# A two-layer graph step with nearest-neighbour search: two half tiles multiplied in the first reading, second convolution begun at row block 4

## The chip, the core and the metric

The kernel runs on one core of a Trainium2 chip. The metric is device time in microseconds (us) of one execution; smaller is better. TensorE (PE) multiplies, VectorE (DVE) and ScalarE (ACT) do elementwise work, GpSimd (POOL) does elementwise work and issues a few transfers, and SyncE (SP) issues nearly all transfers, one after the other in program order: a transfer that waits holds up every transfer behind it on SP.

## What is computed

```python
def lap_mul(A, x):                       # A: 8192 x 8192, x: 8192 x 128, fp32
    d = 1.0 / sqrt(sum(A, axis=-1))
    return d[:, None] * (A @ (d[:, None] * x))

z = leaky_relu(lap_mul(adj, x) @ W1 + b1, 0.1)
d2 = maximum(sq[:, None] + sq[None, :] - 2 * (z @ z.T), 0)   # sq: row sums of z * z
S = exp(-sqrt(d2 + 1e-10) / 2), kept for the 4 nearest of each row, else 0
out = layernorm(x + lap_mul(S + adj, x) @ W2 + b2)
```

The matrix `adj` has 256 MB, far more than the core's memory holds, and it is needed twice: for the first convolution (`adj` times x scaled by the first degrees) and for the second (by the degrees of `S + adj`, which are known for a row only when its neighbours are).

## The kernel before

`adj` is cut into 8 x 8 tiles (ii, gg) of 1024 x 1024, each brought as two halves of 2 MB (h = 0 and 1, four blocks of 128 rows of the contraction each). Four stages follow each other.

**First reading** (0 to 729 us). SP brings all 64 tiles in the order of `first_reading`, two halves in flight at most, since a half is issued only when the half before it with the same h has landed. VectorE sums every tile into row sums (`sum_tile`); when row ii is complete, `finish_row` makes its degrees and scales x into `y1`. A tile can be multiplied at once only if its `y1` part is known by then: these are the 36 tiles on and below the diagonal (`PRODUCT`: (0,0), then for each k the tiles below (k,k), then (k+1,k+1)). TensorE multiplies them in plain fp32 (`low_half`; 16 matmuls of 512 columns for a tile, and 2 more by the identity that bring back the running sum of the row). The tiles lie in a ring of four halves, so a slot is free when its tile is summed and, if it is one of the 36, multiplied. The diagonal tiles have a place of their own (`park`).

**Second reading** (729 to about 1064 us). The 28 tiles above the diagonal are read again, half by half (`high_half`), and multiplied as three fp32r passes of 8 matmuls: ACT casts the half to its upper part, VectorE makes the rest. Between them run the first layer and the squares of z. Rows are taken in the order 7, 5, 6, 4, 3, 2, 0, 1.

**Search** (1072 to 2257 us). For each of 64 row blocks t, TensorE makes 8 chunks of scores (`search`), ACT copies each out of PSUM, and VectorE finds the eight largest values (`top_values`) and their places (`top_places`). From block `LAG` = 6 on, TensorE also multiplies one half tile of the second convolution per block (`piece`, eight pieces of three matmuls, two behind each pair of chunks). SP brings it in quarters, ACT casts a piece, POOL makes its lower part, and VectorE adds a finished product to `conv2_t` (`follow`; the first eight are copied by ACT, `first_product`). The half tiles come column by column of gg, so they need the second degrees of early row groups only; `CHAINS` lists the row blocks whose degrees are finished together: (0,4), (4,8), then groups of eight. 58 half tiles are multiplied there.

**Late stage** (2257 us to the end). What is left of the second convolution is read in units of 1 MB (a quarter of a tile): 12 units of three lagged tiles, then 16 units for each of eight groups. A unit is multiplied either raw in fp32 or split in three fp32r passes (`upper_passes`, `lower_pass`); of the 12 lagged ones four are split. The four neighbours of each row are gathered, weighted and added, and the dense layer and the norm close each group.

Of the kernel before, what the change touches and what calls it, by code (L numbers as in the profile page):

```python
# [4 lines left out]
def resnorm_graph_kernel(nc, x_in, adj_in, w1_in, b1_in, w2_in, b2_in, out):  # L5
# [22 lines left out]
    LAG = HALF + 2  # L28
# [17 lines left out]
    CHAINS = [(0, HALF), (HALF, PER)] + [(g * PER, (g + 1) * PER) for g in range(1, SUPERS)]  # L46

    def piece_tile(w):
        return (w % SUPERS, 0, w // SUPERS) if w < PERIOD else (w // 2 % SUPERS, w // PERIOD, w % 2)

    def piece_product(w):
        return w if w < PERIOD else PERIOD + (w - PERIOD) // 2

    def product_starts(w):
        return w < PERIOD or w % 2 == 0

    def product_ends(w):
        return w < PERIOD or w % 2 == 1

    BESIDE = piece_product(2 * BEHIND - 1) + 1  # L60
# [17 lines left out]
    Y2_SPLIT_AT = {LAG_UNITS - 10 + 2 * j if j < LATE - 1 else LAG_UNITS - 3: j for j in SPLIT_TILES}  # L78
# [32 lines left out]
    def part_no(g, first):  # L111
        return g + 1 + (first > 0)

# [42 lines left out]

    def row_start(k):
        return sum(2 * right_of(i) for i in range(k))

    def high_tiles():  # L160
        return [(k, j) for k in range(1, SUPERS) for j in range(right_of(k))]
# [11 lines left out]
    KEPT_NO = {PRODUCT[p]: i for i, p in enumerate(KEPT)}  # L173
# [12 lines left out]
    with ctx:  # L186
# [27 lines left out]
        half_sum = at("half_sum", C, [P, HCOLS])  # L214
        lap_t, pre_z, z_sq, d_bcast = works
# [30 lines left out]

        y_stage = at("y_stage", 6 * ROWS + SB * WORD, [P, 2, HALF * F])

        def tile_half(n, h, start=0, size=HCOLS):
            if parked(n):  # L250
# [24 lines left out]
        def y2_source(gg, h):  # L275
            return x_y2[:, h * HALF * F:(h + 1) * HALF * F] if gg < 2 else y2_now[:, h, :]
# [51 lines left out]
        s_prod_half = sem("product_halves_done")  # L328
        s_y1h = sem("y1_upper_parts_ready")
# [84 lines left out]
        def _(sp):  # L414
# [14 lines left out]
            for n in range(TILES1):  # L429
                for k in range(SUPERS):  # L430
                    if n == (LAST_OF[k - 1] + 1 if k > 0 else 2):
                        sp.dma_start(y1[:, k * SB:(k + 1) * SB], x_in[:, k * SB:(k + 1) * SB]).then_inc(s_x, 16)
                ii, gg = TILE[n]
                for h in range(2):
                    free = []
                    if parked(n):
                        if ii > 0:
                            free = tile_used(TILE_NO[ii - 1, ii - 1], h)
                    elif RING_NO[n] >= SLOTS // 2:
                        free = tile_used(ring_tiles[RING_NO[n] - SLOTS // 2], h)  # L440
                    load_half(n, ii, gg, h, tile_half(n, h), free)

            for k, j in high_tiles():
                for h in range(2):
                    v = row_start(k) + j * 2 + h
                    free = tile_used(ring_tiles[v // 2 - 2], h) if v < SLOTS else [(s_prod_half, high_done(raw_before[v]))]
                    load_half(TILES1 + v // 2, down(k), down(k) + 1 + j, h, whole_slot(v), free)
# [26 lines left out]
            def store_group(g):  # L474
                sp.wait_ge(s_y2, g + 2)
# [3 lines left out]
            def next_group(g):  # L479
                sp.wait_ge(s_y2st, g * 16)  # L480
                if g <= 2:
                    sp.wait_ge(s_y2l, 2 * g)
# [7 lines left out]
            def load_quarters(w):  # L490
                ii, gg, h = piece_tile(w)
                for b in range(HALF):
                    if w > 0:
                        sp.wait_ge(s_piece, w * PIECES + (PB * (b + 1) - PIECES))
                    half = (ii * SUPERS + gg) * 2 + h
                    sp.dma_start(quarters[:, b, :], adj_in[half:half + 1, :, b * SB:(b + 1) * SB].rearrange("a p n -> p (a n)")
# [15 lines left out]
            next_group(SUPERS - 1)  # L512
# [57 lines left out]
        def _(pool):  # L570
# [23 lines left out]
            def lower_pieces(w):  # L594
                for i in range(PIECES):
                    b, at_c = i // PB, ds(i % PB * PCOLS, PCOLS)
# [14 lines left out]
            def lower_y2(gg, h):  # L611
                pool.wait_ge(s_y2h, gg * 2 + h + 1)
                nc.gpsimd.tensor_tensor(y2_l[:, h, :], y2_source(gg, h), y2_h[:, h, :].bitcast(fp32),
# [3 lines left out]
            lower_y2(0, 0)  # L617
            for w in range(2 * BEHIND):
                if w > 0 and w % PERIOD == 0:
                    lower_y2(w // PERIOD, 0)  # L620
                if w == SUPERS:
                    lower_y2(0, 1)
                lower_pieces(w)
                if w > 0 and w % PERIOD == 0:
                    lower_y2(w // PERIOD, 1)
                if w % PER == PER - 2 and w // PER + 1 < len(CHAINS) - 1:
                    scale_x(w // PER + 1)

            scale_x(SUPERS)
# [13 lines left out]
        def _(act):  # L643
# [12 lines left out]

            def pre_activation(k):
# [15 lines left out]
            def upper_half(v):  # L673
                act.wait_ge(s_tile[v % 2], (TILES1 + v // 2) * 16 + 16)
# [9 lines left out]
            for p in range(LOW - 1):  # L684
# [5 lines left out]
                if p in KEPT:  # L690
                    keep_product(p)
            upper_y(SUPERS - 1)
# [17 lines left out]
            act.wait_ge(s_prod_half, 2 * PROD2)  # L710
# [17 lines left out]
            def upper_y2(gg, h):  # L728
                if gg < 2:
                    act.wait_ge(s_y2, 3 * gg + h * (1 - gg) + 1 - gg)  # L730
                    if gg > 0:
                        act.wait_ge(s_piece, (h + 1) * SUPERS * PIECES)
                else:
                    act.wait_ge(s_y2now[h], (gg - 1) * 16)
                nc.scalar.copy(y2_h[:, h, :], y2_source(gg, h)).then_inc(s_y2h, 1)
# [16 lines left out]
            def first_product(w):  # L752
                ii = piece_tile(w)[0]
                m = piece_product(w) + PROD2
                act.wait_ge(s_piece, (w + 1) * PIECES)
# [3 lines left out]
            def search(t):  # L759
# [3 lines left out]
                for pos in range(PER // 2):  # L763
# [9 lines left out]
                    if t == LAG - 1 and q == 2:  # L773
                        upper_y2(0, 0)
                    if q == 2 and w == SUPERS - 1:
                        upper_y2(0, 1)
                    if q == 2 and w > 0 and w % PERIOD == PERIOD - 1 and w + 1 < 2 * BEHIND:
                        upper_y2(w // PERIOD + 1, 0)
                    if q == 2 and w > 0 and w % PERIOD == 0:
                        upper_y2(w // PERIOD, 1)  # L780
                    if t == HALF and q == 2:
                        distance_root(0)
                        similarity(0)
                    if g >= 0 and t % PER == 1 and q == 1:
                        distance_root(g + 1)
                    if g >= 0 and t % PER == 1 and q == 2:
                        similarity(g + 1)
                    if g >= 0 and t % PER == 2 and q == 2:
                        degree_root(g + 1)

            for t in range(BLOCKS):
                if t == HALF + 1:
                    degree_root(0)
                if 0 <= t - LAG - 1 < SUPERS:
                    first_product(t - LAG - 1)
# [40 lines left out]
            distance_root(SUPERS)  # L836
            similarity(SUPERS)
            degree_root(SUPERS)
# [20 lines left out]
        def _(dve):  # L859
# [42 lines left out]
            def add_row(k):  # L902
                dve.wait_ge(s_prod_half, high_done(row_start(k + 1) - 1))
                dve.wait_ge(s_low, KEPT_NO[down(k), down(k)] + 1)
# [8 lines left out]
            def lap(k):  # L913
                dve.wait_ge(s_dbc, k * 16 + 16)
                if k == 0:
                    dve.wait_ge(s_low, len(KEPT))
# [73 lines left out]
            dve.wait_ge(s_prod_half, 2 * PROD2)  # L990
# [69 lines left out]
            for t in range(BLOCKS):  # L1060
                g, r, w = t // PER - 1, t % PER, t - LAG
                if t == 0:
# [455 lines left out]
```

## Time and profile before

| | |
|---|---|
| three timed runs | 2754.16, 2745.98, 2751.3 us; median 2751.3 us |
| profiled execution | 2746.8 us, of which the span of the trace is 2745.0 us |
| granted TensorE clock, mean | 0.984 of 2.4 GHz |
| busy: PE, DVE, ACT, POOL | 93%, 83%, 47%, 33% of the span |
| moved by DMA | 701.9 MB, mean 256 GB/s |
| chain that ended last | PE 63%, DVE 4%, ACT 1% of the span |

The busy shares are means over four stages with different limits, so the stages have to be read apart: the windows and the chain of waits give that. A matmul's end is modelled in the trace, so lengths of matmul groups are taken here from start to start. An fp32 matmul shows as two records.

### The profile page before, as it was taken

How to read it: one execution, taken by the hardware profiler on the slowest of the kernel's cores; microseconds unless marked ns; L12 is line 12 of the kernel's file. 1: busy time of each engine (PE TensorE's matmuls, PEld its weight loads, DVE VectorE, ACT ScalarE, POOL GpSimd, SP SyncE). 2: the span in 40 equal slices, each digit the busy share in tenths (PEclk: the TensorE clock that was granted, in tenths of full speed). 3: DMA queues.
4: the chain of work that ended last, by engine and by line, in shares of the span. 5: the costliest groups of instructions: out<-in, count | busy, mean ns of one | idle time of the engine just before them, and what ended most of it. 6: DMA issues, size and time to landing. Idle time of an engine off the chain costs nothing.

```text
span 2745.0 us, 25263 instructions
## 1 busy us (share of the span) xinstructions
PE 2552.0 (93%) x10010; PEld 1669.0 (61%) x10010; DVE 2287.4 (83%) x1105; ACT 1300.9 (47%) x1625; POOL 918.7 (33%) x759
## 2 busy tenths in 40 slices
PE   0479898999999999999999999999999999999998
PEld 0234343344578886567777777777777765656665
DVE  6978889888678887999999999999999995465555
ACT  0000000000366665567676766666676653554653
POOL 0000000000000000045556555555555555677770
PEclk9989999999999999999999999999999999999999
DMA  9999999999689994023434343434334359999996
GB/s 400 382 409 392 396 392 410 395 401 375 258 346 351 358 353 176 1 86 114 131 113 126 114 125 119 125 123 123 121 120 128 115 180 370 392 343 385 378 383 218
DMA packets 108023, 701.91 MB, mean 256 GB/s; under 512 B 14226, under 2 KB 26562, under 8 KB 66434
## 3 DMA queue, kind: packets, MB, share of 16 engines
q1 hardware_dynamic: 98402, 679.09, 65.6%
q0 software_dynamic: 9504, 21.22, 2.2%
q8 instruction: 79, 1.29, 0.2%
q14 instruction: 38, 0.31, 0.0%
HBM read 691.78 MB, written 8.47 MB: 255 GB/s over the span
## 4 chain that ended last, share of the span: by engine, by line
PE 63%; DVE 4%; ACT 1%; issue 0%; DMA 0%; ACTq 0%; DVEq 0%
PE score_ps L1337 26%; PE prod_ps L1398 14%; PE prod_ps L1383 11%; PE prod_ps L1289 7%; PE score_ps L1330 3%; DVE top_at L1022 1%; DVE top L1018 1%; PE score_ps L1460 1%; PE prod_ps L1448 0%; DVE unit_lower L1100 0%; DMA y_lagged<-y_rows 0%; ACT row_out L833 0%; DVE row_out L1146 0%; PE score_ps L1265 0%; PE score_ps L1275 0%
## 5 line engine op out<-in xcount | busy, mean ns | idle before, releaser
L598 POOL TENSOR_TENSOR lower_quarters<-quarters,upper_piece 128x512 fp32r<-128x512 f32 x464 | 591.6, 1298 | 467.3 <-ACT upper_piece L725 467.3
L1211 PE MATMUL prod_ps<-ring,y 128*128 128x512 f32 x672 | 313.9, 626 | 54.0 <-DMA ring<-adj_tiles 54.0
L767 ACT COPY scores_even<-score_ps 128x1024 f32<-128x1024 f32 x256 | 259.8, 1016 | 194.0 <-PE score_ps L1337 188.7
L1337 PE MATMUL score_ps<-z_h 128*128 128x512 f32 x1024 | 351.2, 424 | 0.0
L767 ACT COPY scores_odd<-score_ps 128x1024 f32<-128x1024 f32 x256 | 259.8, 1016 | 188.8 <-PE score_ps L1337 186.5
L867 DVE TENSOR_TENSOR half_sum<-ring 128x4096 f32<-128x4096 f32 x57 | 252.2, 4425 | 100.7 <-DMA ring<-adj_tiles 100.7
L637 POOL DMA_INDIRECT gathered<-y_rows,top_at x256 | 293.8, 1148 | 96.6 <-issue 77.5
L1337 PE MATMUL score_ps<-z_l,z_h 128*128 128x512 f32 x1024 | 322.7, 397 | 0.0
L1337 PE MATMUL score_ps<-z_h,z_l 128*128 128x512 f32 x1024 | 317.1, 391 | 0.0
L1018 DVE MAX8 top<-scores_odd 128x8 f32<-128x8192 f32 x32 | 278.2, 8693 | 30.2 <-ACT scores_odd L767 29.8
L1022 DVE FIND_INDEX8 top_at<-top,scores_even 128x8 uint32<-128x8192 f32 x32 | 277.9, 8685 | 0.0
L1022 DVE FIND_INDEX8 top_at<-top,scores_odd 128x8 uint32<-128x8192 f32 x32 | 277.9, 8685 | 0.0
L1018 DVE MAX8 top<-scores_even 128x8 f32<-128x8192 f32 x31 | 269.5, 8693 | 5.9 <-ACT scores_even L767 4.1
L1211 PEld LDWEIGHTS prod_ps<-ring,y 128*128 128x128 f32 x672 | 133.4, 202 | 229.5 <-issue 186.7
L962 DVE TENSOR_TENSOR lower_ring<-ring,upper_ring 128x2048 fp32r<-128x2048 f32 x112 | 249.9, 2286 | 23.7 <-ACT upper_ring L681 23.7
L1100 DVE TENSOR_TENSOR unit_lower<-unit_raw,unit_upper 128x1024 fp32r<-128x1024 f32 x136 | 159.5, 1221 | 126.6 <-ACT unit_upper L809 126.3
L725 ACT CAST upper_piece<-quarters 128x512 fp32r<-128x512 f32 x464 | 264.9, 622 | 0.0
L681 ACT CAST upper_ring<-ring 128x2048 fp32r<-128x2048 f32 x112 | 208.3, 1908 | 107.8 <-DMA ring<-adj_tiles 55.1
L655 ACT COPY conv_t<-prod_ps 128x1024 f32<-128x1024 f32 x28 | 28.4, 1013 | 482.6 <-PE prod_ps L1211 482.6
L584 POOL DMA_DIRECT2D d_row<-d_rows x1 | 0.6, 558 | 725.5 <-DVE d_rows L970 725.5
L1398 PE MATMUL prod_ps<-unit_raw,y_late 128*128 128x512 f32 x512 | 222.6, 592 | 0.0
L1337 PEld LDWEIGHTS score_ps<-z_h 128*128 128x128 f32 x1024 | 171.9, 189 | 82.4 <-issue 63.2
(143 smaller groups left out, 3845.4 us busy)
## 6 DMA issues: line engine op xcount, KB each, us to landing
ring<-adj_tiles SPq DMA_DIRECT2D x170, 2048.0 KB, 9.7
unit_raw<-adj_tiles SPq DMA_DIRECT2D x140, 1024.0 KB, 8.3
quarters<-adj_tiles SPq DMA_DIRECT2D x232, 512.0 KB, 4.0
park<-adj_tiles SPq DMA_DIRECT2D x14, 2048.0 KB, 9.7
x_y<-x_part SPq DMA_DIRECT2D x12, 512.0 KB, 5.3
y<-x_part SPq DMA_DIRECT2D x8, 512.0 KB, 10.6
work<-d_row POOLq DMA_DIRECT2D x8, 512.0 KB, 8.2
y_rows<-x_y SPq DMA_DIRECT2D x8, 512.0 KB, 5.4
```

Source lines behind the costliest of these rows:

```text
L598: nc.gpsimd.tensor_tensor(lower_quarters[:, b, at_c], quarters[:, b, at_c], upper_pieces[i % UP][:, :].bitcast(fp32), ALU.subtract).then_i ...
L637: nc.gpsimd.indirect_dma_start(gathered[g % 2][:, k, b * F:(b + 1) * F], None, y2_rows, bass.IndirectOffsetOnAxis(ap=near[:, g * PER + b, ...
L725: nc.scalar.copy(upper_pieces[i % UP][:, :], quarters[:, i // PB, i % PB * PCOLS:(i % PB + 1) * PCOLS]).then_inc(s_upiece, 1)
L767: nc.scalar.copy(scores[t % 2][:, c * SB:(c + 1) * SB], score_ps[:, c % 2 * SB:(c % 2 + 1) * SB]).then_inc(s_evac, 1)
L867: nc.vector.tensor_tensor(half_sum[:, :], tile_half(n, 0), tile_half(n, 1), ALU.add).then_inc(s_summed, 1)
L962: nc.vector.tensor_tensor(lower_slot(v, q * 2 * SB, 2 * SB), whole_slot(v, q * 2 * SB, 2 * SB), upper_slot(v, q * 2 * SB, 2 * SB).bitcast( ...
L1018: nc.vector.max(top[:, t, :], scores[t % 2][:, :]).then_inc(s_top, 1)
L1022: nc.vector.max_index(top_at[:, t, :], top[:, t, :], scores[t % 2][:, :]).then_inc(s_at, 1)
L1211: last = nc.tensor.matmul(place(c * BANK), stationary(b), moving(b * SB + c * BANK), start=start and b == 0, stop=stop and b == HALF - 1)
L1337: last = nc.tensor.matmul(score_ps[:, n % 4 * BANK:(n % 4 + 1) * BANK], still[:, t * P:(t + 1) * P], moving[:, n * BANK:(n + 1) * BANK], s ...
L1383: last = nc.tensor.matmul(prod_ps[:, at_ps + at_c:at_ps + at_c + BANK], still[:, h, b * F:(b + 1) * F], moving[:, at_c:at_c + BANK], start ...
L1398: ins = nc.tensor.matmul(prod_ps[:, at_ps:at_ps + BANK], still[:, (k * 2 + b) * F:(k * 2 + b + 1) * F], moving[:, b * SB + c * BANK:b * SB ...
```

## The change

- **Two half tiles kept.** `PARKED_HALVES` = (0,1) half 0 and (2,3) half 0, both above the diagonal. On their first reading they go to a place of their own, `half_park`, and not to the ring. Both use the same 2 MB, and this is the later half of `y1`'s region (row groups 4 to 7). `parked_half` multiplies them in fp32 (8 matmuls and 2 by the identity) as soon as the product of tile (gg,gg) is done: (0,1) behind (1,1), (2,3) behind (3,3). They are left out of the second reading (`HIGH_HALVES`), which has 54 halves and not 56.
- **Two waits on SP.** The load of (2,3) half 0 waits until (0,1) half 0 is multiplied. The load of x for row group 4 stands three tiles later than before and waits until both are multiplied.
- **Second convolution from row block 4.** `LAG` is 4, so 60 half tiles are multiplied beside the search and 8 units of lagged tiles are left, all raw. Since degrees of only two row blocks are known by then, the first column is taken by row blocks: in the first four rounds blocks 0 and 1 of two tiles each, then in turns of three rounds blocks 2 to 5 of a tile, the same of the next, and blocks 6 and 7 of both. `CHAINS` starts with (0,2), (2,6), (6,8), and ACT, VectorE and POOL take the degrees, roots, scalings and splits of these in new places.

```diff
-    LAG = HALF + 2
+    LAG = HALF
...
-    CHAINS = [(0, HALF), (HALF, PER)] + [(g * PER, (g + 1) * PER) for g in range(1, SUPERS)]
+    CHAINS = [(0, 2), (2, PER - 2), (PER - 2, PER)] + [(g * PER, (g + 1) * PER) for g in range(1, SUPERS)]
...
+    def block_of(w, b):
+        if w < SUPERS // 2:
+            return 2 * w + b // 2, 0, b % 2
+        if w < PERIOD:
+            pair, step = (w - SUPERS // 2) // 3, (w - SUPERS // 2) % 3
+            return (2 * pair + step, 0, 2 + b) if step < 2 else (2 * pair + b // 2, 0, PER - 2 + b % 2)
+        return w // 2 % SUPERS, w // PERIOD, w % 2 * HALF + b
...
+    PARKED_HALVES = [(0, 1, 0), (2, 3, 0)]
...
+    HIGH_HALVES = [(k, j, h) for k in range(1, SUPERS) for j in range(right_of(k)) for h in range(2)
+                   if (down(k), down(k) + 1 + j, h) not in PARKED_HALVES]
...
+        half_park = at("half_park", A + HCOLS * WORD, [P, HCOLS])
...
-                    if n == (LAST_OF[k - 1] + 1 if k > 0 else 2):
+                    if n == (LAST_OF[k - 1] + (4 if k == HALF else 1) if k > 0 else 2):
+                        if k == HALF:
+                            sp.wait_ge(s_park_half, len(PARKED_HALVES))
                         sp.dma_start(y1[:, k * SB:(k + 1) * SB], x_in[:, k * SB:(k + 1) * SB]).then_inc(s_x, 16)
...
-                    elif RING_NO[n] >= SLOTS // 2:
-                        free = tile_used(ring_tiles[RING_NO[n] - SLOTS // 2], h)
+                    elif (ii, gg, h) in PARKED_HALVES:
+                        free = [(s_park_half, i) for i in [PARKED_HALVES.index((ii, gg, h))] if i > 0]
...
+            def parked_half(n):
+                ii, gg, h = PARKED_HALVES[n]
+                at_ps = KEPT_NO[ii, gg] % 2 * SB
+                pe.wait_ge(s_low, KEPT_NO[ii, gg] - 1)
+                pe.wait_ge(s_low, KEPT_NO[ii, ii] + 1)
+                for c in range(SB // BANK):
+                    nc.tensor.matmul(prod_ps[:, at_ps + c * BANK:at_ps + (c + 1) * BANK], ident[:, :],
+                                     conv1_t[:, ii * SB + c * BANK:ii * SB + (c + 1) * BANK],
+                                     start=True, stop=False)
+                for b in range(HALF):
...
+                last.then_inc(s_park_half, 1)
...
                 low_half(p, 1)
+                for n, (ii, gg, h) in enumerate(PARKED_HALVES):
+                    if PRODUCT[p] == (gg, gg):
+                        parked_half(n)
...
+                    if q == 2 and 0 <= w < SUPERS // 2:
+                        first_product(2 * w)
...
+                    for n in range(FIRST_CHAINS):
+                        if t == CHAINS[n][1] + 1 and q == 2:
+                            upper_y2(n)
+                        if t == CHAINS[n][1] and q == 2:
+                            distance_root(n)
+                            similarity(n)
```

On SP, in the first reading from behind tile (1,1) on, this stood before (`ring` holds tiles, `park` the diagonal ones, `y_49` is `y1`; a ring load of two halves is one tile; the rows run from (6,0) to (5,3)):

```order
L420 DMA ring<-adj_tiles 128x4096 x22
L420 DMA park<-adj_tiles 128x4096 x2
L432 DMA y_49<-x_part 128x1024
L420 DMA ring<-adj_tiles 128x4096 x18
L420 DMA park<-adj_tiles 128x4096 x2
L432 DMA y_49<-x_part 128x1024
L420 DMA ring<-adj_tiles 128x4096 x14
```

And this stands there now:

```order
L457 DMA ring<-adj_tiles 128x4096 x4
L457 DMA half_park<-adj_tiles 128x4096
L457 DMA ring<-adj_tiles 128x4096 x17
L457 DMA park<-adj_tiles 128x4096 x2
L471 DMA y_49<-x_part 128x1024
L457 DMA ring<-adj_tiles 128x4096 x18
L457 DMA park<-adj_tiles 128x4096 x2
L457 DMA ring<-adj_tiles 128x4096 x6
L471 DMA y_49<-x_part 128x1024
L457 DMA ring<-adj_tiles 128x4096 x8
```

Behind (6,0) and (7,0) a half goes to `half_park`, and the x of row group 4 has moved from directly behind (3,3), the third `park` here, to three tiles behind it.

With their waits, the loads from (6,0) to (2,3) half 0 are now, on SP (`parked_halves_multiplied` is the new semaphore):

```order
L457 DMA ring<-adj_tiles 128x4096 [waits tile_half0_landed,tile_halves_summed]
L457 DMA ring<-adj_tiles 128x4096 [waits tile_half1_landed,tile_halves_summed]
L457 DMA ring<-adj_tiles 128x4096 [waits tile_half0_landed,product_halves_done,tile_halves_summed]
L457 DMA ring<-adj_tiles 128x4096 [waits tile_half1_landed,product_halves_done,tile_halves_summed]
L457 DMA half_park<-adj_tiles 128x4096 [waits tile_half0_landed,parked_halves_multiplied]
```

The last row is (2,3) half 0; before, it was a ring load that waited for the product of (6,0), as the half of (7,0) above it waits for that of (5,0).

On TensorE, the second half of (6,0), then (7,0), (1,1) and (2,1) stood so before (`conv_t` with `ident` brings back a running sum):

```order
L1211 MATMUL prod_ps<-ring,y_49 128x512 x8
L1211 MATMUL score_ps<-ring,y_49 128x512 x16
L1225 MATMUL prod_ps<-conv_t,ident 128x512 x2
L1211 MATMUL prod_ps<-park,y_49 128x512 x16
L1225 MATMUL prod_ps<-conv_t,ident 128x512 x2
L1211 MATMUL prod_ps<-ring,y_49 128x512 x16
```

and stand so now:

```order
L1267 MATMUL prod_ps<-ring,y_49 128x512 x8
L1267 MATMUL score_ps<-ring,y_49 128x512 x16
L1281 MATMUL prod_ps<-conv_t,ident 128x512 x2
L1267 MATMUL prod_ps<-park,y_49 128x512 x16
L1294 MATMUL prod_ps<-conv_t,ident 128x512 x2
L1299 MATMUL prod_ps<-half_park,y_49 128x512 x8
L1281 MATMUL prod_ps<-conv_t,ident 128x512 x2
L1267 MATMUL prod_ps<-ring,y_49 128x512 x16
```

The kept half's ten matmuls stand behind (1,1), which itself stands behind (6,0) and (7,0), and ahead of (2,1).

## Rows read from the trace of the kernel before

**Rows 1.** The page's 40 equal slices of the span (68.6 us each): PE's busy tenths.

```profile
PE   0479898999999999999999999999999999999998
```

**Rows 2.** Windows: PE, PEld, DVE, ACT, POOL busy; granted clock; DMA share; GB/s.

```profile
544.00:612.00 68.00, 67.04 (x165) 30.39 (x166) 59.09 (x29) 4.21 (x6) 0.00 (x0) 0.98 0.98 401
612.00:680.00 68.00, 68.00 (x184) 32.13 (x183) 58.69 (x29) 5.33 (x9) 0.00 (x0) 1.00 0.97 394
```

**Rows 3.** Chain that ended last, second reading: start us, length us, what.

```profile
870.03 21.81 PE prod_ps L1289 x96
```

**Rows 4.** The same chain in the search.

```profile
1127.15 8.61 DVE top L1018
...
1144.55 8.60 DVE top L1018
...
1182.63 0.33 PE score_ps L1330 x4
...
1201.25 0.33 PE score_ps L1330 x4
```

**Rows 5.** Waits of PE in the late stage: us in total, times, longest.

```profile
PE prod_ps L1398 <- issue: 2.3, 1, 2.3
```

**Rows 6.** Timeline of PE in the late stage: start us, length us, ... what.

```profile
2333.19 1.07 PE L1398 MATMUL prod_ps<-unit_upper,y_late_h 128*128 128x512 f32 x4
...
2335.91 1.07 PE L1398 MATMUL prod_ps<-unit_upper,y_late_h 128*128 128x512 f32 x4
```

**Rows 7.** Timeline of PE in the first reading; in brackets the wait before.

```profile
239.56 13.90 PE L1211 MATMUL score_ps<-ring,y 128*128 128x512 f32 x32
...
255.01 13.90 PE L1211 MATMUL prod_ps<-park,y 128*128 128x512 f32 x32
...
270.46 13.90 PE L1211 MATMUL prod_ps<-ring,y 128*128 128x512 f32 x32
...
351.91 9.03 PE L1211 MATMUL prod_ps<-ring,y 128*128 128x512 f32 x16 [6.50 <-DMA ring<-adj_tiles]
```

**Rows 8.** Timeline of DVE: the first addition of a tile, behind its landing.

```profile
236.96 4.43 DVE L867 TENSOR_TENSOR half_sum<-ring 128x4096 f32<-128x4096 f32 x1 [0.83 <-DMA ring<-adj_tiles]
...
271.01 4.42 DVE L867 TENSOR_TENSOR half_sum<-ring 128x4096 f32<-128x4096 f32 x1 [0.52 <-DMA ring<-adj_tiles]
...
315.06 4.43 DVE L867 TENSOR_TENSOR half_sum<-ring 128x4096 f32<-128x4096 f32 x1 [0.69 <-DMA ring<-adj_tiles]
324.85 4.42 DVE L867 TENSOR_TENSOR half_sum<-ring 128x4096 f32<-128x4096 f32 x1 [0.52 <-DMA ring<-adj_tiles]
...
356.86 4.42 DVE L867 TENSOR_TENSOR half_sum<-ring 128x4096 f32<-128x4096 f32 x1 [1.79 <-DMA ring<-adj_tiles]
```

**Rows 9.** Windows of 5 us in the first reading, columns as in rows 2.

```profile
245.00:250.00 5.00, 5.00 (x13) 2.23 (x12) 2.55 (x1) 0.00 (x0) 0.00 (x0) 1.00 0.74 259
...
350.00:355.00 5.00, 3.09 (x4) 1.51 (x5) 4.90 (x4) 0.00 (x0) 0.00 (x0) 0.50 1.01 433
```

**Rows 10.** The page's list of DMA issues: count, KB each, median us to landing.

```profile
quarters<-adj_tiles SPq DMA_DIRECT2D x232, 512.0 KB, 4.0
```

**Rows 11.** Timeline of PE, later in the first reading.

```profile
490.86 13.90 PE L1211 MATMUL prod_ps<-park,y 128*128 128x512 f32 x32
...
506.31 13.90 PE L1211 MATMUL prod_ps<-ring,y 128*128 128x512 f32 x32
...
543.77 8.67 PE L1211 MATMUL prod_ps<-ring,y 128*128 128x512 f32 x16 [5.39 <-DMA ring<-adj_tiles]
```

**Rows 12.** Timeline of DVE there, first additions of a tile.

```profile
497.27 4.43 DVE L867 TENSOR_TENSOR half_sum<-ring 128x4096 f32<-128x4096 f32 x1 [3.80 <-DMA ring<-adj_tiles]
507.05 4.43 DVE L867 TENSOR_TENSOR half_sum<-ring 128x4096 f32<-128x4096 f32 x1 [0.51 <-DMA ring<-adj_tiles]
```

**Rows 13.** Timeline of ACT in the search.

```profile
1193.89 1.02 ACT L767 COPY scores_even<-score_ps 128x1024 f32<-128x1024 f32 x1 [1.22 <-PE score_ps L1337]
...
1248.53 1.28 ACT L745 ACT_TABLE_LOAD   x1
```

More of the change, by code:

```diff
@@ L45, in resnorm_graph_kernel, with y2_part, piece_product, product_starts @@
     LAGGED = EARLY * SUPERS - BEHIND
-    CHAINS = [(0, HALF), (HALF, PER)] + [(g * PER, (g + 1) * PER) for g in range(1, SUPERS)]
[L48 to L60, printed above, removed]
+    CHAINS = [(0, 2), (2, PER - 2), (PER - 2, PER)] + [(g * PER, (g + 1) * PER) for g in range(1, SUPERS)]
+    FIRST_CHAINS, LAST_CHAIN = 3, SUPERS + 1
+    Y2_PARTS = [(0, first, last) for first, last in CHAINS[:3]]
+    Y2_PARTS += [(gg, h * HALF, (h + 1) * HALF) for gg in range(1, EARLY) for h in range(2)]
+    def block_of(w, b):
[5 more added lines that the diff above has]
+        return w // 2 % SUPERS, w // PERIOD, w % 2 * HALF + b
+    def y2_part(gg, block):
+        return next(i for i, (g, first, last) in enumerate(Y2_PARTS) if g == gg and first <= block < last)
+    def piece_product(w, b):
+        ii, gg, block = block_of(w, b)
+        return ii if w < SUPERS // 2 else SUPERS + ii if w < PERIOD else 2 * SUPERS + (w - PERIOD) // 2
+    def product_starts(w, b):
+        return block_of(w, b)[2] == (2 if SUPERS // 2 <= w < PERIOD else 0)
+    def product_ends(w, b):
+        return block_of(w, b)[2] == (1 if w < SUPERS // 2 else PER - 1)
+    BESIDE = piece_product(2 * BEHIND - 1, HALF - 1) + 1
     RAW_SLOTS, UPPER_SLOTS = 6, 4
@@ L172, in resnorm_graph_kernel, with row_kept @@
     KEPT = [p for p in range(LOW) if PRODUCT[p][0] < SUPERS - 1 or PRODUCT[p][1] == SUPERS - 1]
-    KEPT_NO = {PRODUCT[p]: i for i, p in enumerate(KEPT)}
+    KEPT_TILES = []
+    for p in KEPT:
+        KEPT_TILES.append(PRODUCT[p])
+        KEPT_TILES += [(ii, gg) for ii, gg, h in PARKED_HALVES if PRODUCT[p] == (gg, gg)]
+    KEPT_NO = {tile: i for i, tile in enumerate(KEPT_TILES)}
+    HALVES_DONE = 2 * LOW + row_start(SUPERS)
+    def row_kept(ii):
+        return max(i for i, tile in enumerate(KEPT_TILES) if tile[0] == ii) + 1
     def low_done(p, h):
@@ L245, in resnorm_graph_kernel @@
         UP = len(upper_pieces)
+        y2_h_row, y2_l_row = [y[:, :, :].rearrange("p h n -> p (h n)") for y in (y2_h, y2_l)]
         y_stage = at("y_stage", 6 * ROWS + SB * WORD, [P, 2, HALF * F])
         def tile_half(n, h, start=0, size=HCOLS):
+            if (*TILE[n], h) in PARKED_HALVES:
+                return half_park[:, start:start + size]
             if parked(n):
@@ L273, in lower_slot, with y2_source, y2_place @@
             return lower_ring[:, raw_at(v) + start:raw_at(v) + start + size]
[L275 to L276 removed]
+        def y2_source(n):
+            gg, first, last = Y2_PARTS[n]
+            whole = x_y2 if gg < 2 else y2_now[:, :, :].rearrange("p h n -> p (h n)")
+            return whole[:, first * F:last * F]
+        def y2_place(whole, n):
+            gg, first, last = Y2_PARTS[n]
+            return whole[:, first * F:last * F]
         def y1_upper(gg, start=0, size=SB):
@@ L1061, in _ @@
                 g, r, w = t // PER - 1, t % PER, t - LAG
+                if SUPERS // 2 <= w < PERIOD and product_ends(w, 1):
+                    dve.wait_ge(s_piece, w * PIECES + PIECES // 2)
+                    follow(piece_product(w, 0), block_of(w, 0)[0])
                 if t == 0:
@@ L1065, in _ @@
                     top_values(t)
-                if g >= 0 and r == 0:
-                    positive_distances(g + 1)
-                if g >= 0 and r == 1:
-                    degrees(g + 1)
-                if w >= SUPERS and product_ends(w):
+                if g >= 1 and r == 0:
+                    positive_distances(g + FIRST_CHAINS - 1)
+                if g >= 1 and r == 1:
+                    inverse_roots(g + FIRST_CHAINS - 1)
+                if w >= SUPERS // 2 and product_ends(w, HALF - 1):
                     dve.wait_ge(s_piece, (w + 1) * PIECES)
-                    follow(piece_product(w), piece_tile(w)[0])
-                if t == HALF - 1 or t == BLOCKS - 1:
-                    n = 0 if t < PER else SUPERS
+                    follow(piece_product(w, HALF - 1), block_of(w, HALF - 1)[0])
+                ends = [n for n in (*range(FIRST_CHAINS), LAST_CHAIN) if t == CHAINS[n][1] - 1]
+                for n in ends:
                     dve.wait_ge(s_top, t + 1)
```

221 lines of the change are left out of this document (116 added, 105 removed).

## The prediction

> **What bounds the kernel now.** I read the page's slices first, then the windows and the chain of waits stage by stage. PE is busy in nine tenths or more of most slices, but not in the first 600 us [rows 1]. There the transfers set the pace. In the windows, DMA is busy all the time at some 400 GB/s, and PE has no gaps left only from about 544 us on [rows 2]. Behind that PE is the limit almost without a break. In the second reading the chain is one run of matmuls: 96 of them in 21.81 us, so 0.227 us each [rows 3]. In the search, blocks without pieces are set by VectorE, 17.40 us each (1127.15 to 1144.55), and blocks with pieces by PE, 18.62 us each (1182.63 to 1201.25, four pairs of chunks) [rows 4]. In the late stage PE has one wait of 2.3 us that no engine explains, and few others [rows 5]; a split unit takes 2.72 us there, from one upper pass to the same pass of the next unit [rows 6].
>
> So an edit is worth what it saves PE behind 544 us, and ahead of that what it does to the stream of transfers. The change is to be followed in four parts.
>
> **Part 1, the first reading: two new waits of SP.** This is the largest term, and it adds time.
>
> Where does TensorE multiply the first kept half? It starts (7,0) at 239.56, (1,1) at 255.01 and (2,1) at 270.46 [rows 7]. Between the last two are 16 matmuls and two by the identity, 15.45 us, so 0.858 us each. (1,1) ends at 255.01 + 16 x 0.858 = 268.7; the kept half adds ten, 8.6 us, and is done at 277.3. Nothing ahead of that point changes, since PE has no wait in this run of products.
>
> When does SP want to load (2,3)? The tile ahead of it, (7,0), has landed by 236.96, when VectorE's addition of it begins [rows 8]. Before, (2,3) waited only for a ring slot. Now SP stands still until 277.3, and behind it are queued (2,3) half 1, (2,4), (2,1) and all that follows; VectorE's sums and TensorE's next product wait for them. At most two halves are in flight, so the DMA engines run dry at 237. That SP's waits do this shows already before: in 245 to 250 the share fell to 0.74 and the rate to 259 GB/s, where SP waited for the product of (7,0) [rows 9].
>
> How soon is the stream back? Steady tiles land 9.79 us apart (315.06 to 324.85), a half in 4.9 us [rows 8]. A transfer on a quiet queue takes longer than its bytes: 512 KB land 4.0 us from issue [rows 10], of which 1.2 are bytes at 433 GB/s [rows 9]; the other 2.8 are paid once per restart. (2,1) is the fifth and sixth half behind the wait: 277.3 + 2.8 + 6 x 4.9 = 309.5, against 271.0 before [rows 8]. It is 38.5 us late. From there to (6,1) are eight tiles and one load of x (0.5 MB, 1.2 us): at full pace 8 x 9.79 + 1.2 = 79.5 us, where before took 85.9 (271.01 to 356.86) because PE's backlog held ring slots back [rows 8]. So 6.4 us come back and **32 us stay**. PE has no store of landed products to live on: (2,1) is its next one.
>
> The Trainium skill (DMA: Bandwidth & Descriptors, "Where 436 GB/s comes from") holds that HBM transfers are bound at about 358 GB/s per core. The row of 433 GB/s disagrees, and the row decides. By the page a half would take 5.9 us, the ten halves of the two restarts would cost 10 us more, and the time would be about 2803; as the row speaks against it, it gets no chance of its own.
>
> The second wait: x of group 4 stands behind (4,5) now and waits for both kept halves. TensorE starts (3,3) at 490.86 [rows 11]; 32 us later, plus 13.7 for the product and 8.6 for the kept half, gives 545.2. SP gets there when (4,5) has been issued; that tile landed at about 484 before, since (4,6) stood 13 us behind it, and so 516 now. The DMA engines are idle for 29 us more. Then x, (4,6) and (4,3) follow: 545.2 + 2.8 + 1.2 + 19.6 = 568.8 for all of (4,3), against 507.05 [rows 12]. That is 62 us late. (4,7), (5,3), (4,4), x and half of (6,3) take 3 x 9.79 + 1.2 + 4.9 = 35.5 us to land, against 36.7 before (507.05 to 543.77, where PE waited 5.39 us for it) [rows 11, 12]. **61 us** are left when PE has become the limit, and from there nothing gives them back.
>
> Bounds: without the start of 2.8 us at both restarts 55. Above, TensorE comes back from a long wait at the lower clock: after a wait of 6.50 us the granted clock is 0.50, the level of 1.2 GHz, and eight matmuls take 8.9 us in place of 6.9 [rows 7, 9]. I take nothing for it, as the product behind each restart has to wait for its own load anyway; without that cover it is 2 us each, so 65.
>
> **Part 2, the second reading.** Two of 56 halves go, each 24 matmuls: 48 x 0.227 = 10.9 us of PE, which is on the path [rows 3]. Their casts, lower parts and 4 MB of loads go too, hidden beside PE. At the two places the half before has the same h, so one load waits for its predecessor to land; a slot is free three halves ahead, which covers it. If not, 2.8 us each. I take **-10.9**, bounds -10.9 and -5.
>
> **Part 3, the search.** Blocks 4 and 5 go from VectorE's 17.40 to PE's 18.62: +2.4 us [rows 4]. There is no gain elsewhere, as blocks with pieces are PE's anyway. The first groups of degrees are now three. Each ends with VectorE waiting for ACT's root, and ACT loads a table twice for one, 1.28 us each; ahead of the first copy of a pair ACT waits 1.22 us for scores [rows 13]. In block 6 the square root, the exponential and one table load fall on the same pair as the copy of a first product (1.0 us): some 1 us too much, and about as much at the start of block 7. POOL's scalings and lower parts are the same elements in smaller steps, beside its waits for ACT; without that cover 1 us each. I take **+4**, bounds +2.4 and +7.
>
> **Part 4, the late stage.** Four split units go: 4 x 2.72 = 10.9 us of PE, and 4 MB of transfers [rows 6]. The unexplained 2.3 us [rows 5] stand just behind the lagged units, where the next tile has to land; half of it may go as well. I take **-12**. Bounds: -13.2 with all of it, -6 if loads of the next units land too late to use the time.
>
> **Sum.** +61 - 10.9 + 4 - 12 = +42 us, on the profiled execution 2746.8 + 42 = 2789. The median of the runs is 4.5 above that execution, so 2793 for a median.
>
> **Rivals.**
>
> *The waits are hidden (not slower).* TensorE, not the transfers, could set the end of the first reading: from 544 us on it has no gap, and both kept products would fit into its earlier waits of 5 and 6 us [rows 2, 7, 11]. Then Part 1 is 0, the rest -19, the time 2732. It decides at one point: SP must find the first kept half multiplied when (7,0) has landed, at 237, or PE must hold 27 us of landed products at 277. Against it: the product stands behind (7,0) and (1,1) on PE, and (2,1) behind (2,3) on SP. This is also the case in which the change does what its parts aim at.
>
> *Only the first wait costs.* If the transfers behind it run faster than 9.79 us a tile, PE's products of (3,3) may be early enough for SP not to stand at x of group 4: 29 us less, 2764. For it, 5 us windows at 433 GB/s are a little above the mean of 401 [rows 2, 9]. Against it, SP needs (4,5) only, and PE has (7,2), (3,3) and the kept half still ahead.
>
> *The late stage gives nothing back.* If transfers set its pace, the units move up against their loads: 12 us more, 2805. Against it, PE waits little there [rows 5].
>
> **How the numbers follow.** Both waits as worked out, 2793: 0.80. Hidden waits, 2732: 0.06. One wait, 2764: 0.07. Nothing back late, 2805: 0.07. The bounds of the likeliest case reach from 2751 + 55 - 10.9 + 2.4 - 13.2 = 2785 to 2751 + 65 - 5 + 7 - 6 = 2812; with the length of a stall uncertain by a half tile or two the low end is 2775. The range 2775 to 2812 takes in the last rival and leaves out 0.13 and tails. About 0.3%, 8 us, is what a measurement of this kernel can tell from no change. Faster 0.06, within it 0.03, slower 0.91.
>
> **What would show it.** In the changed trace: SP's waits with TensorE's kept-half line as releaser, some 40 and 29 us of idle DMA near 240 and 516 us; waits of TensorE for (2,1) and (4,3) of some 25 and 17 us; the second reading beginning near 790 and not 729, and about 11 us shorter; the first piece of the search two blocks earlier, and the late stage shorter by about 12. I am wrong if DMA stays at 400 GB/s through 240 to 280, or if the start of the second reading moves by less than 50 us.

## The result, and the profile after

The changed kernel takes **2794.97 us** (median of 5 runs, 2791.99 to 2795.15) against 2748.42 before (5 runs, 2742.85 to 2754.16): ratio 1.0164, interval 1.0151 to 1.0178. It is slower by 46.6 us. The forecast was 2793, range 2775 to 2812. The profiled execution took 2795.15 us, span 2793.3.

Where the time went, from the starts of the same work in both traces (the first matmul of the second reading; the end of its last; the load of the lagged rows, which opens the late stage; the end of the span):

| stage | before, us | after, us | difference | forecast |
|---|---|---|---|---|
| first reading | 729.05 | 796.77 | +67.7 | +61 |
| second reading | 336.7 | 329.0 | -7.7 | -10.9 |
| search, with the step to it | 1189.1 | 1189.2 | +0.1 | +4 |
| late stage | 490.2 | 478.4 | -11.8 | -12 |

The sum is +48.3, where the forecast had +42; errors of +6.7, +3.2 and -3.9 cancelled in part. That the time itself came within 2 us of 2793 has a share of luck: the forecast stood on a median before of 2751.3, and with two more runs that median is 2748.42. So each term gets its own account below.

The two waits are there as foreseen. SP's own queue, waits of the first reading by line (us in total, times, longest):

```profile
SPq L457 <- PE prod_ps L1299: 46.8, 1, 46.8
SPq L471 <- PE prod_ps L1299: 37.4, 1, 37.4
```

L1299 is the product of a kept half, L457 the load of a half tile, L471 the load of x. SP issues both within 0.2 us of the end of the product. SP's timeline:

```profile
279.78 0.33 SPq L457 DMA_DIRECT2D half_park<-adj_tiles  x1
...
549.87 0.33 SPq L471 DMA_DIRECT2D y<-x_part  x1
```

TensorE's timeline after, the places of [rows 7, 11]; in brackets the wait ahead:

```profile
241.82 13.90 PE L1267 MATMUL score_ps<-ring,y 128*128 128x512 f32 x32
...
272.72 7.03 PE L1299 MATMUL prod_ps<-half_park,y 128*128 128x512 f32 x16
...
307.07 16.01 PE L1267 MATMUL prod_ps<-ring,y 128*128 128x512 f32 x32 [25.61 <-DMA ring<-adj_tiles]
...
527.36 13.90 PE L1267 MATMUL prod_ps<-park,y 128*128 128x512 f32 x32
...
542.81 7.03 PE L1299 MATMUL prod_ps<-half_park,y 128*128 128x512 f32 x16
...
569.13 16.39 PE L1267 MATMUL prod_ps<-ring,y 128*128 128x512 f32 x32 [17.57 <-DMA ring<-adj_tiles]
...
609.59 9.77 PE L1267 MATMUL prod_ps<-ring,y 128*128 128x512 f32 x16 [5.14 <-DMA ring<-adj_tiles]
```

From top to bottom these are (7,0), the first kept half, (2,1), (3,3), the second kept half, (4,3) and (6,3). Against before, (7,0) is 2.3 us late, (2,1) 36.6, (3,3) 36.5 and (6,3) 65.8. The lateness grows in two steps, one at each wait, and hardly moves between them.

Windows of 5 us in the first reading (columns as in [rows 2]; the last two are DMA share and GB/s):

```profile
240.00:245.00 5.00, 5.00 (x13) 2.27 (x12) 4.93 (x3) 1.96 (x2) 0.00 (x0) 1.00 0.00 0
285.00:290.00 5.00, 0.00 (x0) 0.00 (x0) 0.00 (x0) 0.00 (x0) 0.00 (x0) 0.50 1.00 429
530.00:535.00 5.00, 5.00 (x13) 2.22 (x12) 0.00 (x0) 0.00 (x0) 0.00 (x0) 1.00 0.00 0
```

At 240 and at 530 TensorE works and nothing is loaded. At 285 the loads run at full rate and TensorE stands still, at a granted clock of 0.50. The two no longer overlap.

### The profile page after: what moved, and what is told of

It is laid out like the page before. It is cut to its first block, busy times and chain, and to the rows that moved or that the text cites. A ratio compares the mean times of both kernels' runs of the same rounds, so it can differ in the third digit from the quotient of the medians.

```text
span 2793.3 us, 25328 instructions
## 1 busy us (share of the span) xinstructions
PE 2556.3 (92%) x10002; PEld 1668.0 (60%) x10002; DVE 2271.2 (81%) x1099; ACT 1298.4 (46%) x1641; POOL 934.2 (33%) x777
## 4 chain that ended last, share of the span: by engine, by line
PE 60%; DVE 3%; DMA 2%; ACT 1%; issue 0%; ACTq 0%; SPq 0%; DVEq 0%
PE score_ps L1412 26%; PE prod_ps L1474 12%; PE prod_ps L1459 11%; PE prod_ps L1365 6%; PE score_ps L1405 3%; DMA unit_raw<-adj_tiles 1%; DVE unit_lower L1156 1%; DVE top_at L1075 1%; DVE top L1071 1%; PE score_ps L1536 1%; PE prod_ps L1524 0%; DMA ring<-adj_tiles 0%; ACT unit_upper L862 0%; DMA y_lagged<-y_rows 0%; ACT row_out L886 0%
## 5 line engine op out<-in xcount | busy, mean ns | idle before, releaser
L640 POOL TENSOR_TENSOR lower_quarters<-quarters,upper_piece 128x512 fp32r<-128x512 f32 x480 | 612.1, 1297 | 486.1 <-ACT upper_piece L776 486.1
L920 DVE TENSOR_TENSOR half_sum<-ring 128x4096 f32<-128x4096 f32 x55 | 243.4, 4425 | 103.5 <-DMA ring<-adj_tiles 103.5
L776 ACT CAST upper_piece<-quarters 128x512 fp32r<-128x512 f32 x480 | 273.3, 620 | 0.0
L1015 DVE TENSOR_TENSOR lower_ring<-ring,upper_ring 128x2048 fp32r<-128x2048 f32 x108 | 241.1, 2286 | 25.4 <-ACT upper_ring L729 25.3
L1156 DVE TENSOR_TENSOR unit_lower<-unit_raw,unit_upper 128x1024 fp32r<-128x1024 f32 x128 | 150.0, 1221 | 127.9 <-ACT unit_upper L862 127.8
L729 ACT CAST upper_ring<-ring 128x2048 fp32r<-128x2048 f32 x108 | 200.8, 1908 | 106.5 <-DMA ring<-adj_tiles 72.0
L1412 PEld LDWEIGHTS score_ps<-z_h,z_l 128*128 128x128 f32 x1024 | 192.4, 188 | 46.4
## 6 DMA issues: line engine op xcount, KB each, us to landing
y<-x_part SPq DMA_DIRECT2D x8, 512.0 KB, 10.7
```

The costliest lines, as they stand in the source:

```text
L640: nc.gpsimd.tensor_tensor(lower_quarters[:, b, at_c], quarters[:, b, at_c], upper_pieces[i % UP][:, :].bitcast(fp32), ALU.subtract).then_i ...
L776: nc.scalar.copy(upper_pieces[i % UP][:, :], quarters[:, i // PB, i % PB * PCOLS:(i % PB + 1) * PCOLS]).then_inc(s_upiece, 1)
L920: nc.vector.tensor_tensor(half_sum[:, :], tile_half(n, 0), tile_half(n, 1), ALU.add).then_inc(s_summed, 1)
L1015: nc.vector.tensor_tensor(lower_slot(v, q * 2 * SB, 2 * SB), whole_slot(v, q * 2 * SB, 2 * SB), upper_slot(v, q * 2 * SB, 2 * SB).bitcast( ...
L1412: last = nc.tensor.matmul(score_ps[:, n % 4 * BANK:(n % 4 + 1) * BANK], still[:, t * P:(t + 1) * P], moving[:, n * BANK:(n + 1) * BANK], s ...
```

## Experiments

Theory: SP's two waits drain the transfers, and that is the loss; the other parts pay as forecast. Rivals: the kept products themselves cost TensorE time; only one of the waits costs; the search carries part of it. "First reading" is read from each kernel's trace as above.

**No kept halves (e1).**

```diff
-    PARKED_HALVES = [(0, 1, 0), (2, 3, 0)]
+    PARKED_HALVES = []
-  if n == (LAST_OF[k - 1] + (4 if k == HALF else 1) ...
-      if k == HALF: sp.wait_ge(s_park_half, len(PARKED_HALVES))
+  if n == (LAST_OF[k - 1] + 1 ...
```

> The change without its kept halves: all 56 halves are read again in the second reading, x of group 4 is loaded where it was before, and nothing of the first reading is touched; the search and the late stage are those of the changed kernel. Theory (the two waits of SP drain the transfers, the later parts pay as measured): first reading 729, second 334, the later parts 0 and -12, so about 2736 to 2740 against 2748 before. Rival (the earlier blocks of the second convolution are what costs, in a place that the stages do not show): near the changed kernel's time or at least above 2755.

Measured: 2741.39 us (2734.92 to 2752.70), ratio to the kernel before 0.9969 (0.9952 to 0.9986). The earlier blocks of the second convolution are no loss but a small gain. The first reading in its profiled execution, the longest of the seven, is 743.8 and not the expected 729, though it reads and multiplies as before: e10 below is the same program, and there it is 734.9.

**Kept halves alone (e2).** The parking parts of the diff, put into the kernel before; LAG, chains and blocks of the search as before.

> The kernel before with the kept halves alone: two waits of SP and two kept products, 54 halves in the second reading; search and late stage as before. Theory: first reading +66 to +68, second -8, the rest 0, so about 2805 to 2809. Rival (the search carries part of the loss): less than 2790.

Measured: 2804.91, ratio 1.0204 (1.0187 to 1.0221). First reading 796.1, second 327.7 (-9.0), late stage 491.4. So the whole loss is in the kept halves.

**x four tiles later (e3).**

```diff
-  (4 if k == HALF else 1)
+  (8 if k == HALF else 1)
```

> The changed kernel, but x of group 4 is loaded four tiles later, just ahead of (4,4), with its wait for both kept halves; by then a ring slot has already waited for a product behind the second kept half, so the wait should find the count reached. Theory (each wait costs on its own): the wait of SP at x is near nothing, the first one stays, and some 29 of 65 us come back: about 2763 to 2768. Rival (one dry spell is enough, and the second wait is hidden behind the lateness of the first): 2790 or more. Rival (the kept products on TensorE cost, not the waits): about 2795.

Measured: 2772.13, ratio 1.0087 (1.0071 to 1.0104): 22.8 us came back, 6 fewer than expected. First reading 771.0. The wait at x is gone; the one at (2,3) stays:

```profile
SPq L457 <- PE prod_ps L1299: 44.5, 1, 44.5
```

**(2,3) four tiles later (e5).** In the planner of the first reading:

```diff
+  if k == 1:
+      along = along[1:5] + along[:1] + along[5:]
```

> The changed kernel, but (2,3) is read four tiles later in its row, after (2,4), (2,5), (2,6) and (2,7), so that the first kept half is multiplied before its place is wanted; the wait at x of group 4 stays. Theory: the wait at (2,3) is near nothing, 32 to 37 us come back: about 2758 to 2763, with a wait of SP of some 40 us left at x. Rival (the products cost, not the waits): about 2795. Rival (only the first wait costs): about 2730.

Measured: 2766.60, ratio 1.0062 (1.0045 to 1.0079): 28.4 came back, 4 fewer than expected. First reading 768.1. Now only the wait at x stands:

```profile
SPq L473 <- PE prod_ps L1301: 37.4, 1, 37.4
```

Each wait costs on its own, so "only one costs" falls. But each single edit gave back less than the theory said. Either wait alone made the first reading 39 to 42 us longer, and both together only 67.7. Some 13 us were left that belong to neither.

**Both edits (e6).**

> Both edits together: (2,3) four tiles later, and x of group 4 four tiles later; the two kept halves, their products and the rest of the change stay. Theory (only the two waits of SP cost, and the kept products lie beside transfers): no wait of SP above 10 us for a kept half, first reading near 732, time 2728 to 2733, so faster than both kernels. Second theory, from the two single edits (the lateness of each alone adds up to 13 us more than that of both): 13 us belong to the kept products or the order itself, first reading near 742, time 2741 to 2746. Rival (the products on TensorE cost everything): near 2795.

Measured: 2743.68, ratio 0.9976 (0.9958 to 0.9993). The second theory held. No wait for a kept product is left in SP's table, and the first reading is still 745.0, 15.9 longer than before and 15.0 longer than in e12 below, which has the same order and keeps nothing. The medians add up: e3 stands 28.5 over e6, e5 22.9, the sum 51.4; the changed kernel, with both waits, stands 51.3 over it (by the ratios to the kernel before, which was timed beside each, 30, 24 and 52).

**Counting the landings by turns (e7).** In the second reading the landing semaphore of a half goes by v % 2, not by its place h in the tile:

```diff
-  sp.wait_ge(s_tile[h], tile * 16)
+  sp.wait_ge(s_tile[turn], tile * 16)
```

> As e6_both, but in the second reading the halves count on the two landing semaphores by turns, not by their place in the tile, so that where a half is left out a load no longer waits for the landing of the one just ahead of it. Theory (the second reading lost some 3 us of the 10.9 there): second reading 324 in place of 326 to 327, time 1.5 to 3 us below e6_both. Rival (the loss lies elsewhere): same second reading and time.

Measured: 2745.69, ratio 0.9976 (0.9960 to 0.9991); second reading 325.5 against 326.2 of e6, one execution of each. The expected gain of 1.5 to 3 us isn't there: the medians differ by 2.0 the other way, the ratios not at all. So in e6 the load that waits for its predecessor costs nothing that can be told.

**The kept products, twice and a quarter (e8, e9).** As e6, with

```diff
-  for b in range(HALF):                          # 8 matmuls (16 records), 7.03 us
+  for i, b in enumerate([*range(HALF)] * 2):     # e8
+  for b in [HALF - 1]:                           # e9
```

> As e6_both, but each kept half is multiplied twice over (16 matmuls of 7.03 us more for each, so the kept rows come out wrong). If the kept products lie beside transfers: same time as e6_both within 3 us. If TensorE sets the end of the first reading: up to 14 us more.

> As e6_both, but only one of the four row blocks of each kept half is multiplied (12 of 16 matmuls of each left out, 10.5 us in all, so the kept rows come out wrong). If the kept products lie beside transfers: same time as e6_both within 3 us. If TensorE sets the end of the first reading: up to 10.5 us less.

The counts of 16 and 12 in these two are records, two for each matmul. e9 leaves out three of the four row blocks of each kept half.

Measured: e8 2760.29 (ratio 1.0029, 1.0014 to 1.0043), e9 2733.03 (0.9929, 0.9908 to 0.9950). The first kept half in TensorE's timeline of e8, and then of e9:

```profile
272.96 13.90 PE L1301 MATMUL prod_ps<-half_park,y 128*128 128x512 f32 x32
```

```profile
272.13 1.88 PE L1301 MATMUL prod_ps<-half_park,y 128*128 128x512 f32 x4
```

So TensorE does 13.7 us more or 10.3 less in the two halves, and the median moves by +16.6 and -10.7 (by the ratios, +15 and -13). The kept products, with their matmuls by the identity, take TensorE nothing in e12 below, which keeps nothing, and about 6.9 us in e9, 17.2 in e6 and 30.9 in e8; over the 730.0 of e12 the first reading is 6.6, 15.0 and 32.1 longer, in one execution of each. **A kept product is on the path in full**, with no wait of SP for it. TensorE's waits for loads from 240 us to the end of the first reading, in e12, e9, e6 and e8, show that none of it went into them:

```profile
PE prod_ps L1267 <- DMA ring<-adj_tiles: 29.1, 10, 5.5
```

```profile
PE prod_ps L1269 <- DMA ring<-adj_tiles: 31.8, 9, 8.2
```

```profile
PE prod_ps L1269 <- DMA ring<-adj_tiles: 27.8, 8, 7.6
```

```profile
PE prod_ps L1269 <- DMA ring<-adj_tiles: 29.0, 8, 7.8
```

The windows show why. Before, then e6, e8 and e9; the second window is that of the second kept half:

```profile
240.00:300.00 60.00, 58.56 (x137) 25.57 (x136) 46.85 (x21) 3.74 (x4) 0.00 (x0) 1.00 0.93 374
480.00:544.00 64.00, 57.88 (x135) 25.23 (x134) 54.94 (x25) 3.04 (x3) 0.00 (x0) 1.00 0.96 393
```

```profile
240.00:300.00 60.00, 60.00 (x141) 26.53 (x140) 43.13 (x19) 4.99 (x5) 0.00 (x0) 1.00 0.80 314
480.00:544.00 64.00, 64.00 (x151) 28.34 (x150) 48.74 (x22) 4.99 (x5) 0.00 (x0) 1.00 0.84 336
```

```profile
240.00:300.00 60.00, 60.00 (x142) 26.52 (x140) 44.10 (x19) 3.98 (x4) 0.00 (x0) 1.00 0.71 278
480.00:544.00 64.00, 64.00 (x153) 28.61 (x154) 51.24 (x25) 4.21 (x6) 0.00 (x0) 1.00 0.73 290
```

```profile
240.00:300.00 60.00, 60.00 (x141) 26.54 (x140) 45.98 (x20) 5.00 (x5) 0.00 (x0) 1.00 0.90 352
480.00:544.00 64.00, 62.30 (x146) 27.27 (x144) 51.77 (x24) 4.05 (x4) 0.00 (x0) 1.00 0.92 372
```

The longer the kept product, the lower the DMA share: 0.93, 0.90, 0.80, 0.71 in the first window. A tile of the ring that TensorE multiplies is freed by that product, and only a few slots exist. A product put in between holds the slots of the tiles behind it, and SP waits that much longer for a product of the ring. In the window of 240 to 300, its waits for them in e9, e6 and e8 (us in total, times, longest):

```profile
SPq L458 <- PE prod_ps L1269: 23.0, 3, 9.2
```

```profile
SPq L458 <- PE prod_ps L1269: 28.5, 3, 14.5
```

```profile
SPq L458 <- PE prod_ps L1269: 35.5, 3, 21.7
```

The longest grows by 5.3 and 7.2 us, the kept product by 5.2 and 6.9. So TensorE's later waits of 5 and 6 us were no slack to put it in: a delay of TensorE comes back as a delay of the loads. That more slots would loosen this was not tried.

**Controls (e10 to e12, e4).** e10 is e1 again. e12 is e1 with the order of e5 and nothing kept. e4 keeps the first half only. e11 is the changed kernel, with its two waits, and the quarter products of e9:

```diff
-  PARKED_HALVES = [(0, 1, 0), (2, 3, 0)]
+  PARKED_HALVES = [(0, 1, 0)]        # e4
```

> The kernel of e1 (the change without its kept halves) once more, since its seven times lay between 2735 and 2753. A kept half costs TensorE 8.6 us in the first reading and saves 24 x 0.227 = 5.4 us in the second. If every product of the first reading is on the path, leaving both out gives 2 x 3.2 = 6 us: 2736 to 2741 against 2744 of e6, and under the kernel before by more than its interval. If the first reading has slack for them, it is slower than e6 by up to 11: 2750 or more.

> As e1, with (2,3) read four tiles later as in e5, and nothing kept. Theory (the order costs nothing, the 16 us of e6 are the kept products): same time as e1 within 4 us, first reading below 740. Rival (the other order costs): up to 16 us more, 2755.

> The changed kernel with one kept half, (0,1) half 0: nothing else wants its place, so (2,3) does not wait, and x of group 4 finds it multiplied. Theory (no wait, one product of 8.6 us on the path, 5.4 back in the second reading): e1 plus 3 us, about 2740 to 2746. Rival (a kept half lies beside transfers): e1 less 5, about 2736.

> The changed kernel with both waits, but one of four row blocks of each kept half multiplied (12 of 16 matmuls of each left out, so the kept rows come out wrong). Theory (SP's waits end when the kept product ends, so the product is a part of them): 10.5 us less, 2783 to 2786, and each wait of SP 5 us shorter. Rival (the dry spell covers the product): 2795.

| kernel | us | ratio to before | first reading |
|---|---|---|---|
| e10, nothing kept | 2741.84 | 0.9959 (0.9945 to 0.9972) | 734.9 |
| e12, nothing kept, other order | 2739.49 | 0.9950 (0.9934 to 0.9965) | 730.0 |
| e4, one half kept, no wait | 2741.85 | 0.9962 (0.9951 to 0.9974) | 735.4 |
| e11, both waits, quarter products | 2783.87 | 1.0117 (1.0102 to 1.0133) | 780.9 |

The other order costs nothing. e10 came out just above its forecast of 2736 to 2741. e6, in the order of e12 and with both halves kept, stands 4.2 us over e12 (7 by the ratios); with the 10.5 that it gets back in the second reading this makes 15 to 18 for its two products, in line with the 15.0 read from the traces. e11 is 11.1 us under the changed kernel, and its waits are 6.1 and 5.2 us shorter:

```profile
SPq L457 <- PE prod_ps L1299: 40.7, 1, 40.7
SPq L471 <- PE prod_ps L1299: 32.2, 1, 32.2
```

So where SP waits for a kept product, that product is a part of the wait. e4 settles nothing: with e10 as the base the theories gave 2745 and 2737, and it lies halfway, its interval some 3 us to each side. e12 is the fastest with the whole output, below both kernels; its interval overlaps that of e10.

## Why the prediction came out as it did

**The waits of SP (Part 1, forecast +61, measured +67.7; above its upper bound of 65).** The mechanism of the waits was right: SP stands at (2,3) and at x of group 4 until the kept products end, and the transfers run dry. The first wait was the mis-sized term, 37 and not 32. Of this, 2.3 us are the execution's: (7,0) began that much later already, so the kept half ended at 272.72 + 7.03 = 279.75, not at 277.3. The edit didn't do it: (7,0) begins at 242.98 in e10, which keeps nothing, and at 239.62 in e3, which keeps both halves. The step that failed is "So 6.4 us come back". VectorE's timeline after, first additions of (2,3), (2,1) and (6,1), shows less:

```profile
292.42 4.42 DVE L920 TENSOR_TENSOR half_sum<-half_park,ring 128x4096 f32<-128x4096 f32 x1 [46.55 <-DMA ring<-adj_tiles]
...
312.00 4.43 DVE L920 TENSOR_TENSOR half_sum<-ring 128x4096 f32<-128x4096 f32 x1 [0.52 <-DMA ring<-adj_tiles]
...
394.07 4.43 DVE L920 TENSOR_TENSOR half_sum<-ring 128x4096 f32<-128x4096 f32 x1 [1.81 <-DMA ring<-adj_tiles]
```

(2,3) was there 12.6 us after its issue, exactly the 2.8 + 2 x 4.9 of the forecast. From (2,1) to (6,1) went 82.1 us, not 79.5; against [rows 8] the lateness fell from 41.0 to 37.2, so 3.8 came back. The second wait was forecast at 29 and took 65.8 - 36.5 = 29.3. Another 1.9 came behind it. The bound of 65 had allowed 2 us at each restart, but neither a late start nor the smaller return.

**What the 61 was made of was wrong.** The rival of hidden waits said that the kept products "would fit into its earlier waits of 5 and 6 us" and that the time would then be 2732. In e6 the waits are hidden and the time is 2743.68, since the products alone make the first reading some 15 us longer. The forecast's own sum had them inside the waits, so the total didn't suffer. The reason did: moving the two waits out of the way gives back 51 us, not 67.

A price was missing that the trace of before already held. A kept half is ten matmuls of 0.858 us [rows 7], 8.6 us; left in the second reading it is 24 of 0.227 [rows 3], 5.4. Keeping it costs TensorE 3.2 us net, waits or not. The Trainium skill (FP8 and Floating Point Precision, "TensorE Precision Notes") says that a true fp32 product takes four passes through the array; the trace agrees, 0.858 against 0.227 for one fp32r matmul, 3.8 times.

**The rate.** 429 GB/s at the restart agrees with [rows 9], and not with the limit of 358 that the forecast named as an alternative. The Trainium skill (HBM Reference, "Specifications (TRN2)") ties that share to two cores streaming at once, and puts a core alone at about 425; the 429 of this one core agree.

**The second reading (Part 2, -10.9; measured -7.7).** The size was right in e3, e5, e6, e7 and e9, with -10.0 to -11.2; e2 gives -9.0, e8 -7.7 and e11 -4.9. In the changed kernel's profiled execution 1.5 us went into longer waits of TensorE, and its busy time fell by 9.2 only. Windows of that stage, before and after:

```profile
729.05:1065.75 336.70, 334.81 (x1488) 270.66 (x1486) 272.42 (x148) 217.60 (x125) 4.85 (x9) 0.99 0.89 344
```

```profile
796.77:1125.80 329.03, 325.63 (x1440) 262.37 (x1438) 263.24 (x144) 210.16 (x121) 4.83 (x9) 0.99 0.87 339
```

The forecast's reason for its weaker bound, that a load waits for the half ahead of it, cost nothing in e6, as e7 shows. What made the difference between these executions stays open.

**The search (Part 3, +4; measured 0.1).** The cost was there, and something else hid it. From the first search of the second row block (VectorE, line of the eight largest) to the load of the lagged rows the kernel before takes 2254.84 - 1109.66 = 1145.2 us, the changed one 2314.95 - 1166.27 = 1148.7, 3.5 more. The other eleven kernels with the new search give 1148.7 too, and e2, with the old one, 1145.2. The forecast had 2.4 for the two blocks, 1 for block 6 and 1 for the start of block 7. In block 6 TensorE waits for two copies of ACT that stand behind the table loads, 1.1 us together; up to 1320 us there is no other such wait, so the 1 us of block 7 is what didn't come:

```profile
1256.02 0.40 PE L1405 MATMUL score_ps<-neg_half_sq,ones_bf 3*128 3x512 bf16 x4 [0.50 <-ACT scores_even L818]
...
1261.30 0.40 PE L1405 MATMUL score_ps<-neg_half_sq,ones_bf 3*128 3x512 bf16 x4 [0.57 <-ACT scores_odd L818]
```

The stretch ahead of it, from the split of z to that search, took 41.4 before and 37.9 after, because TensorE ran its first scores at another clock. TensorE's timeline, the first scores before, and then after:

```profile
1072.38 1.22 PE L1337 MATMUL score_ps<-z_h 128*128 128x512 f32 x2
```

```profile
1132.21 0.73 PE L1412 MATMUL score_ps<-z_h 128*128 128x512 f32 x2
```

e6 has the slower form again (41.3 us), with the new search; e2, with the old one, has the faster. So it doesn't come from the edit of the search. Over the whole stretch from 1068.29 to 1112 before, the granted clock was 0.88; after, from 1128.3 to 1170, it was 1.00.

**The late stage (Part 4, -12; measured -11.8).** The twelve other kernels: e1, e3, e5 and e6 give -12.0 to -12.2, the others with the earlier blocks -9.5 (e10) to -12.9 (e8), and e2, without them, +1.2. The cause and the size were right. The unexplained wait of 2.3 us is gone, of which the forecast counted half; two other waits there are longer by 0.8 and 0.3.

**Why slower.** The waits cost 51, the kept products 15 to 16 in the first reading and -8 to -10 in the second, the search 3.5, the late stage -12: +47 to +51 against 46.6 of the medians.

## What to carry to other kernels

A wait put into the queue that issues the loads can cost most of its length, if few loads are in flight: here two waits of 84 us in all, with the kept products in them, made the first reading 68 us longer, and 51 of them came back when both waiting loads stood four tiles later. Find what the release stands behind, and move the waiting load, not the work. Before keeping data to save a second reading, compare what its product costs at the first place and at the second; here fp32 was dearer than three passes of the split form. And where a small ring couples transfers and TensorE, waits of TensorE for loads are no slack: test by making the work there twice as long.

## What was not expected of the hardware

The length of the first reading differs between executions of one kernel: 743.8 and 734.9 us in e1 and e10, which are the same program. TensorE's first scores took 1.22 or 0.73 us for the same two matmuls, at a granted clock of 0.88 and 1.00 over that stretch, which moved the start of the search by 3.5 us, as much as the edit itself cost there. Both are larger than some terms of the sum, so a stage of one execution says less than a stretch compared in many kernels.
